# Linear attention: earlier tiles by a running state of feature products in place of squared scores

## The chip, the cores and the metric

The kernel runs on one core of a Trainium2 chip. A core has TensorE (PE; its weight loads are listed as PEld), VectorE (DVE), ScalarE (ACT), GpSimd (POOL) and SyncE (SP), which here only issues DMAs. The engines run their own instruction streams and meet at semaphores. The metric is the device time of one execution in microseconds (us), and less is better.

## The reference, cut to what matters

Three layers follow each other on x of shape [2, 1024, 128]: a linear attention, a feed-forward layer with local attention, an RWKV layer, and the feed-forward layer again. Only the first is changed.

```python
def taylor_exp(x):                      # d = 16
    x2 = (x[..., :, None] * x[..., None, :]).reshape(*x.shape[:-1], d * d) / r2
    return jnp.concatenate([ones, x / rrd, x2 / rd], axis=-1)
...
q = (hidden_states @ Wq).reshape(b, l, N_HEADS, FEAT_DIM)    # 16 heads of 16
k = (hidden_states @ Wk).reshape(b, l, N_HEADS, FEAT_DIM)
v = (hidden_states @ Wv).reshape(b, l, N_HEADS, V_DIM)       # 16 heads of 64
...
```

Each query takes a causal sum over keys, weighted by the product of the feature maps of q and k, divided by the sum of the weights. With s = q.k / 4 the weight is 1 + s + s^2/2 = ((s + 1)^2 + 1) / 2. So it can be had from a score that is squared, or from feature vectors that are multiplied out.

## The kernel before

The first stage (function `linear_attention`) has two blocks. The early block projects x to q and k, splits them into bfloat16 parts, writes these to DRAM (`put_out`, SP) and reads them back stacked for the scores (`gather`, twelve DMAs for one step). It also projects the values: 32 units (`project_values`, L377), 28 in the early block and 4 at the start of the next.

The second block holds eight steps, one for each of 2 batches and 4 groups of 4 heads. A step has 1024 tokens in 8 tiles of 128, and goes over the 36 pairs (j, i) with i <= j, j the tile of the queries and i that of the keys (`UNITS`). For a pair PE makes the scores (L566, 8 matmuls of bfloat16), ACT squares s + 1 (L661), on a diagonal pair DVE adds 1 and masks (L688), and PE weighs the values with the result (L619, 8 matmuls of float32, each a 64-column half of the array). The 1 that the off-diagonal pairs still lack comes from prefix sums of the values (POOL, L532, and PE, L604). For each tile j DVE then divides by the sum (L693, L695, L698), PE turns the result (L581), ACT copies it (L655), and after half a step PE multiplies it by Wo (L588) and DVE adds it to x (L681). PE works in the order of the code, with the scores three pairs ahead. The steps are a loop over pairs of steps (three passes), and the last two steps are written out.

After this stage POOL scales tables for the feed-forward layer (L239) at the end of its queue, all engines meet, and the feed-forward layer begins with a normalisation (L150).

Of the kernel before, what the change touches and what calls it, by code (L numbers as in the profile page):

```python
# [23 lines left out]
UNITS = [(j, i) for j in range(NT) for i in range(j + 1)]  # L24
NU = len(UNITS)

# [23 lines left out]
def shape_constants():  # L50
# [3 lines left out]
    ones = np.ones((P, P), np.float32)  # L54
    m, n = np.arange(P)[:, None], np.arange(P)[None, :]
    causal = (m <= n).astype(np.float32)
    square = np.stack([ident, ident - mean, mean, ones, causal], axis=1)
# [27 lines left out]
def build(nc, t_in, out):  # L85
    nc.disable_value_cache = True
    ctx = ExitStack()
    with ctx:
# [9 lines left out]
        ps = [ctx.enter_context(nc.psum_tensor(f"bank{i}", [P, CH], F32)) for i in range(8)]  # L98
# [9 lines left out]
        ident, centre, mean, ones, causal = (square[:, k, :] for k in range(5))  # L108
# [82 lines left out]
        def add_stream(dve):  # L191

            for c in range(NCH):
# [6 lines left out]
                   lambda e, c: e.wait_ge(a_x, 2 * B * NHG + 2),  # L200
# [60 lines left out]
        linear_attention(nc, t_in, sb, sem, ps, dram, xT, y0, ident, ones, causal, eps_col,  # L261
# [56 lines left out]
def linear_attention(nc, t_in, sb, sem, ps, parts, xT, y0, ident, ones, causal, eps_col,  # L318
# [8 lines left out]
    NS, NA = 3, 4  # L327
    HALF = P // 2
# [4 lines left out]
    stacked, v_copied = sem("a_stacked"), sem("a_v_copied")  # L333
    v_proj, v_by_act, v_by_dve, v_ones = sem("a_v_proj"), sem("a_v_by_act"), sem("a_v_by_dve"), sem("a_v_ones")
    scored, squared, weighed, diagonal = sem("a_scored"), sem("a_squared"), sem("a_weighed"), sem("a_diagonal")
    prefixed, prefix_used = sem("a_prefixed"), sem("a_prefix_used")
    z_in, z_inv, y_out = sem("a_z_in"), sem("a_z_inv"), sem("a_y_out")
    y_turned, y_copied, heads_out = sem("a_y_turned"), sem("a_y_copied"), sem("a_heads_out")
    NIT = B * NHG
    with ExitStack() as stack:  # L340
        def s(name, shape, dt=F32):
            return sb(name, shape, dt, stack)
        v_now = s("v_now", [P, 2, NT, HG, NV])
        values = s("values", [P, B * NT, AH, NV])
        q_stack = s("q_stack", [P, 2, HG, N], BF16)
        k_stack = s("k_stack", [P, 2, HG, N], BF16)

        def gather(sp, it):

            b, hg, side = it // NHG, it % NHG, it % 2  # L350
            if not isinstance(it, int):
                b, hg, side = sp.snap(b), sp.snap(hg), sp.snap(side)
            for qk, st_ in enumerate((q_stack, k_stack)):
                for r, pair in enumerate(PAIRS):
                    src = parts[qk, pair[qk], bass.ds(hg * (HG * AF), HG * AF), bass.ds(b * N, N)]
                    sp.dma_start(st_[r * AF:(r + 1) * AF, bass.ds(side, 1), :, :],
                                 src.rearrange("(h f) n -> f h n", h=HG)).then_inc(stacked, 16)

        def copy_values_of(pool, step, side):
            b, hg = step // NHG, step % NHG  # L360
            pool.tensor_copy(v_now[:, side], values[:, bass.ds(b * NT, NT), bass.ds(hg * HG, HG), :])\
                .then_inc(v_copied, 1)

        wv = s("wv", [P, AH * AV])

        late_by = ["act", "dve", "act", "dve"]
        LATE = len(late_by)
        v_late = {eng: sem("a_v_late_" + eng) for eng in sorted(set(late_by))}

        def take_late(eng, name):  # L370
            for n, by in enumerate(late_by):
                if by == name:
                    take_values(eng, 2 * B * NT - LATE + n, ps[3 + n][:, :], v_late[name])

        def project_values(pe, v, bank):
            b, j = divmod(v // 2, NT)
            pe.matmul(bank, y0[:, b, 1 + j * P:1 + (j + 1) * P], wv[:, (v % 2) * CH:(v % 2 + 1) * CH],  # L377
                      start=True, stop=True).then_inc(v_proj, 1)

        def take_values(eng, v, bank, done):  # L380

            eng.wait_ge(v_proj, v + 1)
            copy = eng.copy if eng is nc.scalar else eng.tensor_copy
            copy(values[:, v // 2, 8 * (v % 2):8 * (v % 2) + 8, 0:AV],
                 bank.rearrange("p (h e) -> p h e", h=8)).then_inc(done, 1)

        with ExitStack() as early:
            wqk = sb("wqk", [P, 2, AH * AF], F32, early)
            part = sb("part", [P, 4, 3, 2, CH], BF16, early)
            rest = sb("rest", [P, 2, CH], F32, early)  # L390
            NQK, NVU = 4 * NCH, 2 * B * NT - LATE


            with nc.Block() as block:
# [23 lines left out]
                @block.gpsimd  # L418
                def _(pool):
                    start["set_constants"](pool)  # L420
                    pool.memset(values[:, :, :, AV:NV], 1.0).then_inc(v_ones, 1)
                    pool.wait_ge(v_ones, 1)
                    pool.wait_ge(v_by_act, NT)
                    pool.wait_ge(v_by_dve, NT)
                    copy_values_of(pool, 0, 0)

                @block.tensor
                def _(pe):
                    start["turn_input"](pe)
                    normalise(pe)  # L430
                    pe.wait_ge(ld_w, 48)
                    pe.wait_ge(ln_done, NCH)

                    def values_of(v):
                        at_least(pe, (v_by_act, v_by_dve)[v % 2], v // 2 - 1)
                        project_values(pe, v, ps[4 + v % 4][:, :])

                    for u in range(NQK):
                        c, g = divmod(u, 4)
                        at_least(pe, r1_done, u - 3)  # L440
                        pe.matmul(ps[u % 4][:, :], wqk[:, g // 2, (g % 2) * P:(g % 2 + 1) * P], y0_chunk(c),
                                  start=True, stop=True).then_inc(proj, 1)
                        values_of(u)
                    for v in range(NQK, NVU):
                        values_of(v)

                @block.scalar
                def _(act):
# [6 lines left out]
                    for u in range(NQK):  # L455
# [3 lines left out]
                        act.copy(part[:, u % 4, 0, (u // 4) % 2, :], ps[u % 4][:, :]).then_inc(p1_done, 1)  # L459
                        if u >= 1:  # L460
                            second(u - 1)
                        if u % 2 == 0:
                            take_values(act, u, ps[4 + u % 4][:, :], v_by_act)
                    second(NQK - 1)
                    for v in range(NQK, NVU, 2):
                        take_values(act, v, ps[4 + v % 4][:, :], v_by_act)

                @block.vector
                def _(dve):
# [6 lines left out]
                    for u in range(NQK):  # L476
                        dve.wait_ge(p1_done, u + 1)
                        at_least(dve, p3_done, u - 1)
                        dve.tensor_tensor(rest[:, u % 2, :], ps[u % 4][:, :], part[:, u % 4, 0, (u // 4) % 2, :],
# [3 lines left out]
                        if u % 2:  # L483
                            take_values(dve, u, ps[4 + u % 4][:, :], v_by_dve)
                    third(NQK - 1)
                    for v in range(NQK + 1, NVU, 2):
                        take_values(dve, v, ps[4 + v % 4][:, :], v_by_dve)


        v_prefix = s("v_prefix", [P, 2, HG, NV])  # L490
        wo_slot = s("wo_slot", [P, 2, D])
        sq = s("sq", [P, NA, HG, P])
# [4 lines left out]
        y_feat = s("y_feat", [P, 2, N])  # L497
        score_bank = ps[0:NS]
        y_bank = ps[3:5]
        turn_bank = ps[5]  # L500
        out_bank = ps[6:8]
        with nc.Block() as block:
            @block.sync
            def _(sp):
                def load_wo(it):
                    sp.wait_ge(stacked, (it + 1) * (16 * 2 * len(PAIRS)))
                    sp.wait_ge(heads_out, it * 2 + 4)
                    hg = it % NHG if isinstance(it, int) else sp.snap(it % NHG)
                    sp.dma_start(wo_slot[:, :, :], t_in["a_wo"][bass.ds(hg * (2 * P), 2 * P), :]
                                 .rearrange("(c p) n -> p c n", p=P)).then_inc(ld_wo, 16)  # L510

                load_wo(0)
                start["load_tables"](sp)
                with sp.Fori(1, NIT) as it:
                    sp.wait_ge(heads_out, it * 2 + 2)
                    gather(sp, it)
                    load_wo(it)

            @block.gpsimd
            def _(pool):  # L520
                def prefix_sums(step, side):
                    uses = step * (NT - 2)
                    if not isinstance(step, int):
                        uses = pool.snap(uses)
                    pool.wait_ge(v_copied, step + 1)
                    for j in range(1, NT - 1):
                        pool.wait_ge(prefix_used, uses + j)
                        before = v_now[:, side, 0]
                        if j > 1:
                            before = v_prefix[:, (j - 1) % 2]  # L530
                            pool.wait_ge(prefixed, uses + j - 1)
# [3 lines left out]
                def next_values(step, side):  # L535
                    pool.wait_ge(heads_out, step * 2 + 2)
                    copy_values_of(pool, step, side)

                prefix_sums(0, 0)
                next_values(1, 1)  # L540
                prefix_sums(1, 1)
                with pool.Fori(1, NIT // 2) as pair:
                    for side in range(2):
                        step = pair * 2 + side
                        next_values(step, side)
# [1061 lines left out]
```

## Time and profile before

| what | value |
|---|---|
| median of three runs | 1402.52 us (1400.33 to 1402.80) |
| profiled execution | 1404.09 us |
| its span, first to last instruction | 1402.2 us |
| PE busy | 1150.9 us (82%) |
| DVE, ACT, POOL busy | 846.7, 855.2, 510.4 us |
| mean granted clock of TensorE | 0.952 |

The page has the busy time of each engine, the clock that TensorE was granted, the queues of the DMAs, and the costliest groups of instructions. A matmul of float32 stands in the trace as two records. The ends of matmuls are modelled and overlap the next one's start, so a price of PE is best read from one start to the next, not from a mean duration. The start of a weight load (PEld) marks the start of a matmul group.

### The profile page before, as it was taken

The numbers are of one execution on the slowest core, as the hardware profiler recorded it, in microseconds if no ns is written. First come the engines' busy times: TensorE is split into PE (matmuls) and PEld (weight loads), VectorE is DVE, ScalarE is ACT, GpSimd is POOL, SyncE is SP. The second block draws the span as 40 slices with busy tenths as digits, with TensorE's granted clock in tenths as the row PEclk, the third lists the DMA queues.
The fourth block names the chain that finished last, engine by engine and source line by source line (L and its number), as shares of the span: only waits on it lengthen the run. The fifth ranks groups of instructions, "written<-read, shape, count | busy, mean of one in ns | idle before, by whom it ended". The sixth has DMA issues, their size and how long they took to land. (4 is left out here: it accounts for less than half of the span.)

```text
span 1402.2 us, 43578 instructions
## 1 busy us (share of the span) xinstructions
PE 1150.9 (82%) x15200; PEld 795.0 (57%) x15200; DVE 846.7 (60%) x1610; ACT 855.2 (61%) x2278; POOL 510.4 (36%) x291
## 2 busy tenths in 40 slices
PE   6779899899986898999989878215798989898985
PEld 3357677677762566666666653101366666666664
DVE  3523223333324877777777745994787777777763
ACT  5435566555553676767767666623467767676774
POOL 0011111111132654554555521841464555545440
PEclk9989999999997999999999998657899999999997
DMA  2851112221001101010110100000110010201001
GB/s 70 214 170 46 32 30 52 52 52 44 14 2 38 32 17 32 15 30 22 30 30 15 30 1 16 0 0 23 31 28 20 16 30 15 53 15 30 15 16 30
DMA packets 32411, 49.37 MB, mean 35 GB/s; under 512 B 4309, under 2 KB 20521, under 8 KB 32041
## 3 DMA queue, kind: packets, MB, share of 16 engines
q1 hardware_dynamic: 32296, 47.70, 13.5%
q8 instruction: 90, 1.47, 0.5%
q14 instruction: 25, 0.20, 0.0%
HBM read 23.57 MB, written 7.34 MB: 22 GB/s over the span
## 5 line engine op out<-in xcount | busy, mean ns | idle before, releaser
L1071 ACT ACTIVATE prob<-bank,neg_max 128x128 f32<-128x128 f32 x512 | 180.2, 385 | 67.5 <-DVE neg_max L1206 67.4
L888 PE MATMUL bank<-wqkv,h 128*128 (+1 forms) x384 | 199.4, 646 | 25.2 <-DVE h L1143 16.2
L1308 POOL TENSOR_TENSOR prob<-prob,p_inv 128x1024 f32<-128x1024 f32 x64 | 121.3, 1896 | 250.9 <-DVE p_inv L1213 250.9
L1295 POOL TENSOR_TENSOR rot_b<-rot_a,rot_b 128x1024 f32<-128x1024 f32 x64 | 151.0, 2360 | 142.1 <-DVE rot_b L1188 142.1
L661 ACT ACTIVATE sq<-bank,eps_col 128x512 f32<-128x512 f32 x288 | 174.7, 699 | 12.4 <-PE bank L566 11.6
L619 PE MATMUL bank<-v_now,sq 128*64 128x65 f32 x3584 | 144.0, 221 | 4.6 <-issue 4.6
L688 DVE SCALAR_TENSOR_TENSOR sq_diag<-sq,square 128x512 f32<-128x512 f32 x64 | 45.3, 709 | 149.6 <-ACT sq L661 149.6
L1301 POOL TENSOR_TENSOR rot_a<-rot_b,qk_scale 128x1024 f32<-128x1024 f32 x64 | 121.7, 1902 | 29.7 <-ACT qk_scale L1061 29.6
L566 PE MATMUL bank<-q_stack,k_stack 96*64 96x128 bf16 x2304 | 116.5, 222 | 19.2 <-ACT sq L661 12.6
L619 PEld LDWEIGHTS bank<-v_now,sq 128*64 128x64 f32 x3584 | 124.6, 138 | 4.8 <-issue 4.8
L532 POOL TENSOR_TENSOR v_prefix<-v_prefix,v_now 128x260 f32<-128x260 f32 x40 | 29.5, 738 | 252.5 <-PE bank L604 252.4
L888 PEld LDWEIGHTS bank<-wqkv,h 128*128 128x128 f32 x384 | 69.8, 201 | 89.4 <-issue 74.3
L1071 ACT ACTIVATION_READ_ACCUMULATOR prob<-bank,neg_max 128x1 f32 x512 | 114.9, 224 | 0.0
L566 PEld LDWEIGHTS bank<-q_stack,k_stack 96*64 96x64 bf16 x2304 | 82.0, 110 | 51.4 <-ACT sq L661 25.2
L1186 DVE TENSOR_TENSOR rot_a<-bank,rot 128x512 f32<-128x512 f32 x128 | 88.4, 691 | 36.2 <-ACT qk_sq L1053 22.3
L1053 ACT ACTIVATE qk_sq<-bank 128x512 f32<-128x512 f32 x128 | 71.3, 625 | 62.2 <-PE bank L888 62.2
L655 ACT COPY y_feat<-bank 128x256 f32<-128x256 f32 x64 | 23.8, 372 | 134.4 <-PE bank L581 134.4
L999 PE MATMUL bank<-hn,w 128*128 128x256 f32 (+1 forms) x384 | 94.0, 397 | 6.9 <-DVE hn L1245 6.6
L999 PEld LDWEIGHTS bank<-hn,w 128*128 128x128 f32 (+1 forms) x384 | 70.9, 186 | 35.1 <-issue 13.7
L925 PE MATMUL bank<-square,rot_a 128*128 128x128 f32 x512 | 77.4, 285 | 14.8 <-POOL rot_a L1301 14.5
L790 ACT ACT_TABLE_LOAD x64 | 82.1, 1283 | 1.1
L937 PE MATMUL bank<-square,prob 128*128 128x128 f32 x512 | 68.1, 276 | 17.1 <-DVE hid L1254 10.6
(135 smaller groups left out, 2638.2 us busy)
## 6 DMA issues: line engine op xcount, KB each, us to landing
v_mix<-v_nat SPq DMA_DIRECT2D x64, 256.0 KB, 3.7
parts_dram<-part SPq DMA_DIRECT2D x16, 384.0 KB, 6.4
q_stack<-parts_dram SPq DMA_DIRECT2D x48, 128.0 KB, 3.8
k_stack<-parts_dram SPq DMA_DIRECT2D x48, 128.0 KB, 4.0
rot<-in_rot SPq DMA_DIRECT2D x2, 1024.0 KB, 6.4
wqkv<-in_wqkv SPq DMA_DIRECT2D x1, 1536.0 KB, 15.9
w<-in_w SPq DMA_DIRECT2D x4, 341.0 KB, 3.6
x_tok<-in_x SPq DMA_DIRECT2D x4, 256.0 KB, 3.9
```

Source lines behind the costliest of these rows:

```text
L566: last = pe.matmul(score_bank[k % NS][r:r + HALF, h * P:(h + 1) * P], k_stack[0:KROWS, side, h, i * P + r:i * P + r + HALF], q_stack[0:KRO ...
L619: last = pe.matmul(y_bank[j % 2][r:r + HALF, h * NV:(h + 1) * NV], a[:, h, r:r + HALF], v_now[:, side, i, h, :], start=(j == 0 and h == 0) ...
L661: act.activation(sq[:, k % NA], score_bank[k % NS][:, :].rearrange("p (h n) -> p h n", h=HG), ACT.Square, bias=eps_col[:, 2:3], scale=0.25 ...
L790: f(*args)
L888: last = pe.matmul(bank[:, :], h[:, par, b, :], wqkv_flat[:, bass.ds(layer1 + k * INNER, INNER)], start=True, stop=True)
L925: last = pe.transpose(turn_bank[k][:, c * P:(c + 1) * P], rot_a[:, b, k * INNER + c * P:k * INNER + (c + 1) * P], ident)
L999: last = pe.matmul(hid_bank[c][0:m, k * BP:(k + 1) * BP], w1[:, k * HID + c0:k * HID + c0 + m], hn[:, :], start=True, stop=True, skip_grou ...
L1071: last = act.activation(prob[:, b, hd, :], sim_bank[half][:, hh * P:(hh + 1) * P], ACT.Exp, bias=neg_max[:, b, half, hh:hh + 1], accum_out ...
L1186: dve.tensor_tensor(ra, x, tab(k, 0, DH), ALU.mult)
L1295: pool.tensor_tensor(rot_b[:, b, :], rot_a[:, b, :], rot_b[:, b, :], ALU.add)\
L1301: pool.tensor_tensor(rot_a[:, b, :].rearrange("p (h d) -> p h d", d=DH), rot_b[:, b, :].rearrange("p (h d) -> p h d", d=DH), qk_scale[:, b ...
L1308: pool.tensor_tensor(prob[:, b], prob[:, b], p_inv[:, b, :].unsqueeze(2).to_broadcast([P, HEADS, P]), ALU.mult)\
```

## The change

The second block is rewritten. Only the diagonal pairs (64 tiles n, eight steps of eight) still go through scores and squares. For everything that lies before a tile, a state is kept: for each head the sum over earlier keys of (features of the key) times (value and a 1). The features are the products of the 17 numbers (1, x/2) with each other, each unordered pair once: 17 x 9 = 153, since 17 places on a ring are reached by 9 steps. Of these 126 go to a main tile and 27 to a rest tile of 32 columns (`features`, L424 in the new file: two products with two SBUF inputs each, 4 x 126 and 4 x 27 wide, one input repeated 9 times, the other read as overlapping rows of 9).

A tile now has: on POOL the key features; on DVE the query features, the mask and the division; on PE the scores of its own tile (4 matmuls, full width), its own weighing (8), the product with the state (8, and 4 for the rest), the update of the state (8, and 4 of 32 columns), five transposes of the query features, two of the result; on ACT copies of the state (390 wide), of the turned features (512 and 128) with the weights of the products as a scale, the copy of the result and the square. Results of one tile share a single pair of PSUM banks. The values and the token-major q and k are projected for one batch at a time: 24 units in the early block, and 24 more between the fourth and the fifth step (`n == ALL // B - 1`). Nothing is looped; Wo is loaded once; `gather` for a step is issued when the scores of the step two before it are done.

```diff
-UNITS = [(j, i) for j in range(NT) for i in range(j + 1)]
-NU = len(UNITS)
...
+        def features(eng, main, rest_, x, done):
+            lead = [list(d) for d in x.ap][:-1]
+            for out, (lo, hi) in zip((main, rest_), PARTS_OF):
+                own = x[:, :, lo:hi].unsqueeze(3).to_broadcast([P, HG, hi - lo, REACH])
+                reach = bass.AP(tensor=x.tensor, offset=x.offset + lo, ap=[*lead, [1, hi - lo], [1, REACH]])
+                out = out[:, :, 0:(hi - lo) * REACH].rearrange("p h (i d) -> p h i d", d=REACH)
+                last = eng.tensor_tensor(out, own, reach, ALU.mult)
+            last.then_inc(done, 1)
...
-                        pool.tensor_tensor(v_prefix[:, j % 2], before, v_now[:, side, j], ALU.add)\
-                            .then_inc(prefixed, 1)
...
+                    pool.wait_ge(x_wrapped, b * NT + j + 1)
+                    made = keys_with(n) - 1
+                    at_least(pool, updated, made - 1)
+                    x = x_ext[:, j, 1, hg * HG:(hg + 1) * HG, :]
+                    features(pool, feat_k[:, made % 2], rest_k[:, made % 2], x, fk_in)
...
+                def own_tile(n):
+                    s_, j, hg = place(n)
+                    pe.wait_ge(masked, n + 1)
+                    at_least(pe, y_out, n)
...
+                def earlier_tiles(n):
...
+                    pe.wait_ge(f_main_out, i)
+                    pe.wait_ge(state_out, keys_with(n - 1))
...
+                    for h in range(HG):
+                        for r in range(0, P, HALF):
+                            pe.matmul(y_of(h)[r:r + HALF], f_main[:, side, h, r:r + HALF], st[:, h, :],
+                                      start=False, stop=False, skip_group_check=True)
+                    pe.wait_ge(f_rest_out, i)
...
+                def update(n):
...
+                    pe.wait_ge(fk_in, made + 1)
+                    at_least(pe, state_out, made)
...
+                    own_tile(n)
+                    earlier_tiles(n)
+                    update(n)
+                    turn_features(n + 1)
+                    turn_y(n - 1)
+                    if n + 2 < ALL:
+                        scores(n + 2)
+                    if j in (5, 6):
+                        output(2 * s_, j - 5)
+                    if j in (1, 2):
+                        output(2 * s_ - 1, j - 1)
+                    if n == ALL // B - 1:
...
+                        for v in range(UNITS_B):
+                            if v >= 4:
+                                tokens_taken(pe, 1, v - 4)
+                            project_tokens(pe, 1, v, token_bank[v % 4])
...
+                    take_state(n)
+                    take_main(n + 1)
+                    take_rest(n + 1)
+                    copy_y(n - 1)
+                    square(n + 2)
...
+                    mask_own(n + 1)
+                    last = n == ALL // B - 1
+                    if not last:
+                        query_features(n + 2)
...
+                    normalise_tile(n)
```

PE before, the end of tile j = 3 and the beginning of tile j = 4 of a step (ISA is a register instruction that a loop needs; `sq` the squared scores, `v_now` the values, `square` holds the identity and the ones):

```order
L566 MATMUL bank<-q_stack,k_stack 64x128 x8
L613 ISA
L619 MATMUL bank<-v_now,sq_diag 64x65 x8
L596 ISA
L602 ISA
L604 MATMUL bank<-v_prefix,square 64x260 x2
L563 ISA
L566 MATMUL bank<-q_stack,k_stack 64x128 x8
L615 ISA
L619 MATMUL bank<-v_now,sq 64x65 x8
```

PE of the change, one whole tile inside a step (`f_main` and `f_rest` are the turned query features, `feat_k` and `rest_k` the key features, L661 and L665 turn the query features of the next tile, L673 the result of the tile before, L595 makes scores two tiles ahead):

```order
L607 MATMUL bank<-values,sq_diag 64x65 x8
L624 MATMUL bank<-state,f_main 64x65 x8
L630 MATMUL bank<-state,f_rest 64x130 x4
L644 MATMUL bank<-values,feat_k 64x65 x8
L649 MATMUL bank<-values,rest_k 32x65 x4
L661 MATMUL bank<-square,feat_q 128x128 x4
L665 MATMUL bank<-square,rest_q 128x128
L673 MATMUL bank<-square,y_tok 128x128 x2
L595 MATMUL bank<-q_stack,k_stack 128x128 x4
```

The pair of scores and weighing that came once for each (j, i) comes once for each tile, and nine kinds of matmul with four widths of the array stand in its place.

DVE before, one tile (mask, sum, reciprocal, division):

```order
L688 SCALAR_TENSOR_TENSOR sq_diag<-sq,square 128x512 [waits a_squared]
L693 TENSOR_SCALAR z_sum<-bank 128x4 [waits a_weighed]
L695 RECIPROCAL z_rec<-z_sum 128x4 [waits a_z_in]
L698 TENSOR_TENSOR y_tok<-bank,z_rec 128x256 [waits a_y_turned,a_z_inv]
```

DVE of the change, one tile (mask of the next tile, query features of the tile after that, then the division of this one):

```order
L785 SCALAR_TENSOR_TENSOR sq_diag<-sq,square 128x512 [waits a_y_summed,a_squared]
L424 TENSOR_TENSOR feat_q<-x_ext 128x4x126 [waits a_f_rest_turned,a_x_wrapped]
L424 TENSOR_TENSOR rest_q<-x_ext 128x4x27
L803 TENSOR_SCALAR z_sum<-bank 128x4 [waits a_y_summed]
L805 RECIPROCAL z_rec<-z_sum 128x4 [waits a_z_in]
L808 TENSOR_TENSOR y_tok<-bank,z_rec 128x256 [waits a_y_turned,a_z_inv]
```

The division stands behind the mask and two feature products of later tiles, where before it stood behind one mask.

## Rows read from the trace of the kernel before

**Rows 1.** Order of time, both ends of the second block (start, duration, engine, line).
```profile
72.39 0.38 SPq L509 DMA_DIRECT2D wo_slot<-in_a_wo  x1
...
80.82 0.64 PE L619 MATMUL bank<-v_now,sq_diag 128*64 128x65 f32 x16
...
415.48 1.13 PE L588 MATMUL bank<-y_feat,wo_slot 128*128 128x512 f32 x2
...
420.61 1.28 ACT L157 ACT_TABLE_LOAD   x1 [3.11 <-PEq L502]
```

**Rows 2.** SP's waits at the early block's end (total us, times, longest).
```profile
SPq L416 <- DMA parts_dram<-part: 6.2, 1, 6.2
```

**Rows 3.** Order of time, two pairs (j, i) one after the other on PE.
```profile
405.45 0.28 PEld L566 LDWEIGHTS bank<-q_stack,k_stack 96*64 96x64 bf16 x8
...
405.67 0.55 PEld L619 LDWEIGHTS bank<-v_now,sq 128*64 128x64 f32 x16
...
406.14 0.28 PEld L566 LDWEIGHTS bank<-q_stack,k_stack 96*64 96x64 bf16 x8
```

**Rows 4.** Order of time, a turn of the result between two pairs.
```profile
409.64 0.55 PEld L619 LDWEIGHTS bank<-v_now,sq 128*64 128x64 f32 x16
...
410.26 0.20 PEld L581 LDWEIGHTS bank<-square,y_tok 128*128 128x128 f32 x2
...
410.63 0.25 PEld L566 LDWEIGHTS bank<-q_stack,k_stack 96*64 96x64 bf16 x8 [0.17 <-issue]
...
410.81 0.37 ACT L655 COPY y_feat<-bank 128x256 f32<-128x256 f32 x1 [2.61 <-PE bank L581]
...
411.08 3.00 ACT L661 ACTIVATE sq<-bank,eps_col 128x512 f32<-128x512 f32 x5
```

**Rows 5.** Feed-forward layer: eight transposes; first and last of 48 matmuls of 64x64.
```profile
560.65 0.98 PEld L925 LDWEIGHTS bank<-square,rot_a 128*128 128x128 f32 x8 [0.39 <-issue]
...
568.95 0.27 PE L910 MATMUL bank<-kT,qT 64*64 64x64 f32 x1
...
569.88 0.27 PE L914 MATMUL bank<-kT,qT 64*64 64x64 f32 x2
```

**Rows 6.** One of two records of a 512-wide float32 matmul, idle in brackets.
```profile
57.31 0.19 PEld L377 LDWEIGHTS bank<-wv,y 128*128 128x128 f32 x1 [0.24 <-issue]
```

**Rows 7.** Order of time, the last mask and division of the stage on DVE.
```profile
414.12 0.69 DVE L688 SCALAR_TENSOR_TENSOR sq_diag<-sq,square 128x512 f32<-128x512 f32 x1 [4.63 <-ACT sq L661]
...
415.60 0.16 DVE L693 TENSOR_SCALAR z_sum<-bank 128x4 f32<-128x4 f32 x1 [0.79 <-PE bank L619]
...
416.10 0.42 DVE L698 TENSOR_TENSOR y_tok<-bank,z_rec 128x256 f32<-128x256 f32 x1
```

**Rows 8.** Order of time, DVE beside POOL, with two SBUF inputs and with one.
```profile
404.56 2.65 POOL L239 TENSOR_TENSOR rot<-rot,gains 128x512 f32<-128x512 f32 x3
...
406.50 1.27 DVE L688 SCALAR_TENSOR_TENSOR sq_diag<-sq,square 128x512 f32<-128x512 f32 x1 [4.06 <-ACT sq L661]
...
567.15 1.90 POOL L1308 TENSOR_TENSOR prob<-prob,p_inv 128x1024 f32<-128x1024 f32 x1 [4.76 <-DVE p_inv L1213]
...
567.27 0.69 DVE L1186 TENSOR_TENSOR rot_a<-bank,rot 128x512 f32<-128x512 f32 x1 [0.19 <-issue]
```

**Rows 9.** Groups of POOL by form (busy, mean ns of one).
```profile
L1295 POOL TENSOR_TENSOR rot_b<-rot_a,rot_b 128x1024 f32<-128x1024 f32 x64 | 151.0, 2360 | 142.1 <-DVE rot_b L1188 142.1
...
L1550 POOL TENSOR_TENSOR r_ev<-r_ex,r_rkv 128x1024 f32<-128x1024 f32 x8 | 27.8, 3492 | 18.8 <-ACT r_ex L1433 18.8
...
L239 POOL TENSOR_TENSOR rot<-rot,gains 128x512 f32<-128x512 f32 x4 | 5.1, 1273 | 0.0
```

**Rows 10.** Idle PE at the start of a loop's pass, one of several.
```profile
170.25 0.41 PE L566 MATMUL bank<-q_stack,k_stack 96*64 96x128 bf16 x8 [2.55 <-issue]
```

**Rows 11.** PE, PEld, DVE, ACT, POOL busy, clock, DMA; by stretch.
```profile
320.00:400.00 80.00, 74.86 (x1814) 60.57 (x1810) 25.31 (x67) 47.03 (x87) 14.38 (x17) 1.00 0.12 26
400.00:480.00 80.00, 59.66 (x658) 34.45 (x654) 43.03 (x78) 36.79 (x98) 32.11 (x23) 0.89 0.09 24
```

More of the change, by code:

```diff
@@ L107, in build @@
         identB = sb("identB", [P, P], BF16)
-        ident, centre, mean, ones, causal = (square[:, k, :] for k in range(5))
+        ident, centre, mean, weight, causal = (square[:, k, :] for k in range(5))
         cols = sb("cols", [P, COLS])
@@ L380, in take_values @@
[L380 to L385, printed above, removed]
+                    sp.dma_start(st_[r * AF:(r + 1) * AF, it % 2, :, :],
+                                 parts[qk, pair[qk], hg * (HG * AF):(hg + 1) * (HG * AF), b * N:(b + 1) * N]
+                                 .rearrange("(h f) n -> f h n", h=HG)).then_inc(stacked[it % 2], 16)
@@ L513, in _ @@
+                gather(sp, 1)
                 start["load_tables"](sp)
-                with sp.Fori(1, NIT) as it:
-                    sp.wait_ge(heads_out, it * 2 + 2)
+                for it in range(2, NIT):
+                    sp.wait_ge(scored, (it - 1) * NT)
                     gather(sp, it)
-                    load_wo(it)
             @block.gpsimd
             def _(pool):
[L521 to L531, printed above, removed]
-                        pool.tensor_tensor(v_prefix[:, j % 2], before, v_now[:, side, j], ALU.add)\
-                            .then_inc(prefixed, 1)
@@ L535, in next_values, with key_features @@
[L535 to L545, printed above, removed]
-                        prefix_sums(step, side)
+                def key_features(n):
+                    s_, j, hg = place(n)
+                    if j == NT - 1:
+                        return
+                    b = s_ // NHG
+                    pool.wait_ge(x_wrapped, b * NT + j + 1)
[3 more added lines that the diff above has]
+                    features(pool, feat_k[:, made % 2], rest_k[:, made % 2], x, fk_in)
@@ L550, in _, with scores @@
             def _(pe):
[L551 to L563 removed]
+                def scores(n):
+                    s_, j, hg = place(n)
+                    if j == 0:
+                        pe.wait_ge(stacked[s_ % 2], (s_ // 2 + 1) * (16 * 2 * len(PAIRS)))
+                    at_least(pe, squared, n - 1)
+                    for h in range(HG):
+                        last = pe.matmul(score_bank[n % 2][:, h * P:(h + 1) * P],
+                                         k_stack[0:KROWS, s_ % 2, h, j * P:(j + 1) * P],
+                                         q_stack[0:KROWS, s_ % 2, h, j * P:(j + 1) * P],
+                                         start=True, stop=True, skip_group_check=True)
+                    last.then_inc(scored, 1)
@@ L632, in _ @@
-                for n in range(LATE):
-                    if n == 3:
-                        for k in range(NS):
-                            scores(0, 0, 0, k)
-                    project_values(pe, 2 * B * NT - LATE + n, ps[3 + n][:, :])
-                for name in sorted(v_late):
-                    pe.wait_ge(v_late[name], late_by.count(name))
-                with pe.Fori(0, NIT // 2 - 1) as pair:
-                    for side in range(2):
-                        attend(pe.snap(pair * 2 + side), side, False)
@@ new lines, in turn_y, with output @@
+                def turn_y(n):
+                    if n < 0:
+                        return
+                    pe.wait_ge(y_out, n + 1)
+                    at_least(pe, y_copied, n)
+                    for c in range(2):
+                        last = pe.transpose(turn_at[:, c * P:(c + 1) * P], y_tok[:, n % 2, c * P:(c + 1) * P], ident)
+                    last.then_inc(y_turned, 1)
+                def output(g, c):
+                    if g < 0:
+                        return
+                    s_, half = divmod(g, 2)
+                    if c == 0:
+                        pe.wait_ge(ld_wo, 16)
+                        pe.wait_ge(y_copied, s_ * NT + (half + 1) * (NT // 2))
+                        at_least(pe, a_x, g)
+                    last = pe.matmul(out_bank, wo[:, 2 * (s_ % NHG) + c, :],
+                                     y_feat[:, c, half * CH:(half + 1) * CH], start=(c == 0), stop=(c == 1))
+                    if c == 1:
+                        last.then_inc(heads_out, 1)
@@ new lines, in copy_y @@
+                def copy_y(n):
+                    if n < 0:
+                        return
+                    s_, j, hg = place(n)
+                    act.wait_ge(y_turned, n + 1)
+                    at_least(act, heads_out, 2 * (s_ - 1) + j // (NT // 2) + 1)
+                    act.copy(y_feat[:, :, j * P:(j + 1) * P], turn_at.rearrange("p (c n) -> p c n", c=2))\
+                        .then_inc(y_copied, 1)
+                square(0)
+                square(1)
+                for n in range(ALL):
+                    take_state(n)
[3 more added lines that the diff above has]
+                    square(n + 2)
+                    if n == ALL // B - 1:
+                        for v in range(0, UNITS_B, 2):
+                            take_tokens(act, 1, v, token_bank[v % 4])
```

455 lines of the change are left out of this document (253 added, 202 removed).

## The prediction

> **What bounds the kernel now.** I read the busy times by stretch first, then the stage in order of time. The second block runs from 72.4 to 420.6 us, 348 us of a span of 1402.2 [rows 1]; what lies behind it is not touched. Inside it PE is busy 74.9 of 80 us at clock 1.00, with DVE at 25 and POOL at 14 [rows 11], so PE's order of work sets the time. A step takes (415.48 - 80.82) / 8 = 41.8 us [rows 1]. Its unit is the pair (j, i): 0.69 us from one to the next, 0.22 for the scores and 0.47 for the weighing [rows 3]. The 36 pairs are 24.8 us of the step. The other 17 are turns, prefix sums, output and waits at the diagonals. The reader should see that a turn costs more than its two transposes: the weighing ahead of it takes 0.62 instead of 0.47, and the turn 0.37 [rows 4]. I take 0.15 us for each change of the width of the array from this.
>
> The early block ends when SP has waited 6.2 us for the parts to land in DRAM [rows 2]. The change leaves these DMAs alone, and takes four units off PE there, so I keep 72.4.
>
> **The price of a tile on PE after.** All from one start to the next:
> - scores, 4 full-width in place of 8 half-width matmuls, the same columns: 0.22 [rows 3].
> - own weighing, state product, update, each 8 matmuls like the weighing: 3 x 0.47 = 1.41 [rows 3].
> - rest of the state product: 4 matmuls of 64 x 64 are 8 records of 130 columns, 1040 in all. The 48 records of 64 x 64 in the feed-forward layer (16 each of 64, 128 and 64 columns, 4096 in all) take 0.93 us from the first start to the last and 1.2 to the last end [rows 5]. At that pace 0.24 to 0.30: 0.27.
> - rest of the update: 8 records of 65 columns in tiles 32 wide, which no row shows. At the pace of the weighing (1040 columns in 0.47) it is 0.24; half of that if four tiles run at once, 0.47 if only one does. I take 0.24, from the nearest row.
> - seven transposes at 0.98 / 8 = 0.12 [rows 5]: 0.86.
> - output: 4 matmuls of two records, each 0.19 + 0.24 = 0.43 [rows 6], over 8 tiles: 0.43.
> - width changes: two are certain (into the weighing, into the transposes), three more possible (64 x 64 in and out, 32). At 0.15 each 0.30 to 0.75; I take 0.45.
>
> Sum 3.88 us. The first tile of a step has no state product (-0.74), the last no update (-0.71), and five transposes fall away (-0.60): a step is 8 x 3.88 - 2.05 = 29.0 us if PE never waits.
>
> **The chain through DVE.** All tiles share one pair of result banks, so the next weighing waits for the division, and that now stands on DVE behind a mask and two feature products. I count from the end of the four feature transposes. ACT hears of them about 0.3 us later (two transposes begun at 410.26, 0.24 long, copy at 410.81) [rows 4]. It copies 512 (0.60), 128 (about 0.15) and 256 (0.27) wide and then squares: 0.60 is a fifth of 3.00, 0.27 the distance from copy to square [rows 4]. The square ends at about 2.0. Mask 0.69 [rows 7], to 2.7. Features: 504 elements at the mask's price of 512, 0.69, and 108 at about 0.2, to 3.6. Division from 415.60 to 416.52, 0.92 [rows 7], to 4.5, and PE at 4.6. PE wants it one tile later, after the rest transpose, a turn, scores, output and a width change (0.12 + 0.24 + 0.22 + 0.43 + 0.15 = 1.16) and a slot of 3.88: at 5.04. There is 0.45 us of slack, so the chain alone doesn't bind. ACT has about 2.1 us of work in a slot, DVE 2.7.
>
> A rule of the Trainium skill speaks against 0.69 for the features: the page Vector Engine (DVE) Microarchitecture Reference (section 5.2, Measured stream behaviour on trn2) says that a port keeps full rate only for runs of adjacent words that start on an 8-byte boundary, with 1.30 ns per column for runs at odd words against 1.05. Half of the overlapping rows of 9 start at an odd word, so by the Trainium skill the features cost at most 612 x 0.25 ns = 0.15 us more per tile (an estimate), and if all of it came onto the path the time would be 10 us longer. No row of this trace has such rows.
>
> **The chain through POOL.** DVE and POOL exclude each other where DVE reads two SBUF operands: the mask that started at 406.50 took 1.27 us instead of 0.69, and ended 0.56 after POOL's products did (404.56 + 2.65); a product with one operand in PSUM took 0.69 while POOL ran [rows 8]. Mask and features are of the first kind, the division is not. POOL's key features cost 1.27 for 504 elements, by the product of 512, and 0.41 for 108, at (2360 - 1273) / 512 = 2.12 ns per element and 0.18 fixed [rows 9]: 1.68 us a tile. Together 0.69 + 0.9 + 1.68 = 3.27 us of exclusive work in a slot of 3.88. POOL starts when an update is reported, about 0.3 us before the point from which I counted, and ends at 1.4; DVE uses the port from 2.0 to 3.6; the next POOL product is due at 3.6. They abut. Tiles with an output and without differ by 0.86 us, so some collide. A collision costs up to 1.27, less 0.45 of slack: 0.8. I take three in eight tiles: 2.4 us a step, to 31.4. Bounds: none (29.0), or all eight (35.4).
>
> **The remainder of the stage.** Start: the four late value units go (from 72.4 to the first weighing it was 8.4 us [rows 1]). What is left is scores, square and mask, about 3 us, and 3 more for a first tile without work in flight and at the cold clock: 6. The batch break is new and exposed: PE waits there for the last division, then projects 24 units of 0.86, 20.6 us, which ACT and DVE keep up with (about 0.6 each, in turn); draining and refilling about 3.4: 24. The end is as before, 5.1 (415.48 to 420.61) [rows 1]. The loop's restarts, 2.55 us in the row [rows 10], go; similar gaps may come while the tables load, so I book nothing. POOL scales its tables (12 products) after the last key features and is done before the last tile is out; uncovered it would cost a few us. `gather` has a whole step, 31 us, for twelve DMAs.
>
> Sum: 72.4 + 6 + 8 x 31.4 + 24 + 5.1 = 358.7, against 420.6: 61.9 us less. The profiled execution took 1404.1, its span 1402.2; the median shown is 1402.5, 1.6 below. I forecast 1402.5 - 62 = 1340.5, say 1340.
>
> **Rivals.**
> - PE alone sets the time: no collisions, and the 32-wide matmuls at 0.12 with two width changes. Step 29.0 - 8 x 0.27 = 26.8 to 29.0, the time 1304 to 1321. For it: the chain's slack of 0.45. Against: the abutting uses of the port. Chance 0.17.
> - The port binds in every tile: step 35.4, 32 us more, 1372; with five width changes and 32-wide tiles one at a time (slot 4.41, step +4.2) at most 1406, though a longer slot also gives the port more room. For it: 3.27 of 3.88 us. Chance 0.25, mostly below 1395.
> - Slower: POOL's products over runs of 9 are dear. The break-even is a step of (420.6 - 72.4 - 35.1) / 8 = 39.1 us, 4.9 a tile on the mean; with DVE's 1.6 that needs 3.3 us of POOL, 5.4 ns per element. The dearest product in the trace costs 3492 / 1024 = 3.4 ns [rows 9], which gives 2.1 us plus the fixed parts, about 2.4, and no loss. At 4.0 us of POOL, a tile is 5.6, a step 45, the time 1340 + 8 x 13.6 = 1449. The Trainium skill's page SBUF — State Buffer (section SBUF: two separate sides) has the exclusion work both ways, the later engine blocked for the whole instruction; by that the 3.4 ns would be POOL waiting for DVE and not a dear product, which no row here shows. Chance 0.09, since the other two forms there cost 2.3 and 2.5 ns per element, fixed part included.
> - Slower: the clock. It was 1.00 (2.4 GHz) where PE was busy 74.9 of 80 us and 0.89 on the mean, so partly at 1.2 GHz, in the stretch with 59.7 of 80 [rows 11]. PE would be busy some 29.0 of 31.4 us, like the former. If it fell, PE's 232 us would double, and a quarter of the stage at 1.2 GHz takes the gain away; half gives 1456. Chance 0.05.
>
> **The numbers.** My case (1321 to 1357) has 0.42. Cases below 1306 hold about 0.05 and above 1395 about 0.16, so the range is 1306 to 1395. Faster by over 0.2% (what a measurement of this kernel can tell from no change): 0.42 + 0.17 + 0.25 = 0.84; within 0.2% 0.02; slower 0.14.
>
> **What would show it.** Right: tiles 3.9 to 4.2 us apart inside a step, with short waits of PE before the weighing for the division; features on DVE near 0.7, on POOL near 1.3; masks or features of 1.2 to 2 us where POOL runs; 21 to 25 us of projections in the middle; the second block near 286 us. Wrong: key features above 2 us; a granted clock below 0.9 in the stage; transposes or 32-wide matmuls well above 0.12 and 0.24; a wait for stacked scores; the early block longer than 72.4.

## The result and the profile after

The changed kernel took 1361.65 us at the median of four runs (1356.68 to 1363.7), the kernel before 1401.42 in the same runs (1397.91 to 1402.8): a ratio of 0.9715, 95% interval 0.9682 to 0.9747. It is faster by 40 us, where 62 were forecast. The profiled execution took 1363.7 us, its span is 1361.9.

The changed stage itself came out close to the forecast: its end was forecast for 358.7 us. Both its ends in order of time, for the changed kernel (start, duration, engine, line):

```profile
72.01 0.38 SPq L556 DMA_DIRECT2D a_wo<-in_a_wo  x1
...
75.28 0.70 PE L607 MATMUL bank<-values,sq_diag 128*64 128x65 f32 x8 [1.49 <-DVE sq_diag L785]
...
353.12 1.95 PE L685 MATMUL bank<-y_feat,a_wo 128*128 128x512 f32 x4 [0.51 <-issue]
...
356.08 1.28 ACT L159 ACT_TABLE_LOAD   x1 [3.06 <-PEq L553]
```

Against [rows 1] the stage ends at 356.08 instead of 420.61 us, 64.5 us earlier. The span is only 40.3 us shorter, so 24 us went back in code that the diff does not touch. One tile on PE, from one weighing to the next, answers to [rows 3, 4]:

```profile
153.97 0.69 PE L607 MATMUL bank<-values,sq_diag 128*64 128x65 f32 x16
154.49 0.64 PE L624 MATMUL bank<-state,f_main 128*64 128x65 f32 x16
155.06 0.45 PE L630 MATMUL bank<-state,f_rest 64*64 64x130 f32 x8
155.44 0.69 PE L644 MATMUL bank<-values,feat_k 128*64 128x65 f32 x16
156.05 0.32 PE L649 MATMUL bank<-values,rest_k 128*32 128x65 f32 x8
156.31 0.66 PE L661 MATMUL bank<-square,feat_q 128*128 128x128 f32 x4
156.80 0.27 PE L665 MATMUL bank<-square,rest_q 128*128 128x128 f32 x1
156.91 0.38 PE L673 MATMUL bank<-square,y_tok 128*128 128x128 f32 x2
157.13 0.39 PE L595 MATMUL bank<-q_stack,k_stack 96*128 96x128 bf16 x4
```

The next weighing starts at 157.45, so a tile without an output takes 3.48 us with no wait in it. The windows of an ordinary step (columns as in [rows 11]) show PE as the busiest by far, at full clock:

```profile
110.00:141.00 31.00, 29.16 (x555) 22.69 (x555) 17.86 (x50) 17.05 (x38) 9.72 (x14) 1.00 0.35 52
```

PE's waits between 75 and 356 us (total us, times, longest):

```profile
PE bank L607 <- DVE y_tok L808: 12.1, 17, 2.1
PE bank L624 <- issue: 2.6, 1, 2.6
PE bank L607 <- DVE sq_diag L785: 1.5, 1, 1.5
```

And the prices on DVE and POOL in that stretch (busy us, mean ns, idle before), which answer to [rows 7 to 9]:

```profile
L785 DVE SCALAR_TENSOR_TENSOR sq_diag<-sq,square 128x512 f32<-128x512 f32 x64 | 45.2, 706 | 99.4 <-ACT sq L753 99.4
L424 DVE TENSOR_TENSOR feat_q<-x_ext 128x504 f32<-128x504 f32 x56 | 39.4, 704 | 0.0
L424 DVE TENSOR_TENSOR rest_q<-x_ext 128x108 f32<-128x108 f32 x56 | 16.3, 291 | 0.0
...
L424 POOL TENSOR_TENSOR feat_k<-x_ext 128x504 f32<-128x504 f32 x54 | 57.9, 1072 | 158.5 <-PE bank L649 158.4
```

The features of 504 elements cost about what the mask of 512 costs, and the means lie close to the medians (0.692, 0.677 and 0.264 us on DVE), so few were held up.

**Where the 24 us went.** Behind the stage the lead over the kernel before is 64.5 us until the first feed-forward call enters its loop, and then shrinks by about 5 us at each of five passes to 39 us; from there it stays. DVE in order of time at the first restart of that loop:

```profile
496.27 1.28 DVE L1333 TENSOR_REDUCE neg_max<-bank 128x4 f32<-128x512 f32 x2
500.46 0.28 DVE L1269 COPY h<-y 64x256 f32 x1 [2.91 <-issue]
500.77 0.29 DVE L1270 COPY h<-y 64x256 f32 x1
```

PE meanwhile:

```profile
501.37 2.07 PE L1015 MATMUL bank<-wqkv,h 128*128 x2 [3.13 <-DVE h L1270]
```

DVE stands still for 2.91 us with nothing that it waits for, and PE 3.13 us behind it. In the kernel before, DVE goes on without a gap at the same place:

```profile
560.99 1.28 DVE L1206 TENSOR_REDUCE neg_max<-bank 128x4 f32<-128x512 f32 x2
562.19 0.35 DVE L1142 COPY h<-y 64x256 f32 x1
```

The DMA queues of two passes, 552 to 660 us (packets, MB, share), show what moves at that time:

```profile
q1 hardware_dynamic: 1674, 2.88, 10.6%
q14 instruction: 10, 0.08, 0.3%
```

Ten packets of 8 KB of instructions are fetched in two passes. In the same window of the kernel before none stands in q14. These packets start at the same count of DVE's own instructions in each pass (register and semaphore instructions counted), for instance some 34 places behind the branch and exactly 128 after that, so the stream is DVE's and a packet holds 128 places. The loop has 284. Counted this way, which is good to a place or two, in the kernel before it lies in three packets and ends about 70 places short of the third one's end; in the changed kernel, whose attention code ahead of it is longer, it also lies in three but ends about 6 short. That gave a theory to test: the 24 us are not the cost of what was added, but of where it left the loop.

### The profile page after: what moved, and what is told of

It is laid out like the page before. It is cut to its first block and busy times, and to the rows that moved or that the text cites. A ratio compares the mean times of both kernels' runs of the same rounds, so it can differ in the third digit from the quotient of the medians.

```text
span 1361.9 us, 36517 instructions
## 1 busy us (share of the span) xinstructions
PE 1109.6 (81%) x12344; PEld 743.1 (55%) x12344; DVE 894.3 (66%) x1731; ACT 802.9 (59%) x2230; POOL 547.2 (40%) x369
## 5 line engine op out<-in xcount | busy, mean ns | idle before, releaser
L1015 PE MATMUL bank<-wqkv,h 128*128 (+1 forms) x384 | 208.4, 672 | 39.3 <-DVE h L1270 31.3
L1015 PEld LDWEIGHTS bank<-wqkv,h 128*128 128x128 f32 x384 | 72.4, 208 | 108.1 <-issue 92.6
L424 POOL TENSOR_TENSOR feat_k<-x_ext 128x504 f32<-128x504 f32 x56 | 59.9, 1070 | 158.5 <-PE bank L649 158.4
L729 ACT COPY state<-bank 128x390 f32<-128x390 f32 x56 | 27.2, 485 | 105.5 <-PE bank L649 105.5
L1333 DVE TENSOR_REDUCE neg_max<-bank 128x4 f32<-128x512 f32 x128 | 81.8, 680 | 0.0
L1052 PEld LDWEIGHTS bank<-square,rot_a 128*128 128x128 f32 x512 | 57.0, 142 | 41.3 <-issue 19.1
L1206 ACT ACTIVATE c_sq<-bank 128x256 f32<-128x256 f32 x32 | 12.3, 383 | 113.7 <-PE bank L1106 113.7
L1299 DVE COPY v_nat<-bank 128x512 f32<-128x512 f32 x64 | 44.3, 692 | 50.8 <-PE bank L1015 49.4
L1322 DVE TENSOR_REDUCE ss<-qk_sq 128x16 f32<-128x1024 f32 x64 | 77.5, 1210 | 0.1
```

What stands on the lines that cost most here:

```text
L1015: last = pe.matmul(bank[:, :], h[:, par, b, :], wqkv_flat[:, bass.ds(layer1 + k * INNER, INNER)], start=True, stop=True)
L1052: last = pe.transpose(turn_bank[k][:, c * P:(c + 1) * P], rot_a[:, b, k * INNER + c * P:k * INNER + (c + 1) * P], ident)
L1322: dve.tensor_reduce(ss[:, b, 0, :], qk_sq[:, :].rearrange("p (h d) -> p h d", d=DH), AX.X, ALU.add).then_inc(S["ss_in"], 1)
L1333: dve.tensor_reduce(neg_max[:, b, half, :], sim_bank[half][:, :].rearrange("p (h n) -> p h n", n=P), AX.X, ALU.max, negate=True).then_inc( ...
```

## The experiments

**The loop's place.** The edit in four kernels, with n = 64, 24 and 48 in the changed kernel and 64 in the kernel before; DVE is idle there until 17.5 us (from here on the numbers of lines differ by a few between the kernels):

```diff
+        spare = sb("spare", [P, 64])
...
+                    for k in range(64):
+                        dve.memset(spare[:, k:k + 1], 0.0)
                     normalise(dve)
```

> The changed kernel with 64 one-column memsets ahead of VectorE's first normalisation, where VectorE has nothing to do until 17.5 us. They move every later VectorE instruction 64 places on, half of one 8 KB instruction packet (128 places). Theory, place of the loop: in the changed kernel VectorE's 284-instruction loop of the first feed-forward call ends 6 places short of the end of a packet and its first packet is fetched anew on each pass; moved by 64 places it ends mid-packet like the same loop of the kernel before, so no packet is fetched in the passes, the 3.1 us waits of TensorE on the tile h are gone and the time is 1335 to 1340 us. Rival, the loss comes with the larger program, the wait order or the buffers: the passes stay at 53 to 54 us and the time at 1358 to 1365 us.

> The same with 24 memsets. Place of the loop: the first call's loop now spans four packets (pays as before, about 25 us) and the second call's loop ends 5 places short of the end of a packet, as the first one does in the changed kernel, so it pays too: about 1386 us, with packets fetched in the passes of both calls. Rival: 1358 to 1365 us.

> The same with 48 memsets. Place of the loop: the first call's loop lies within three packets and is free of fetches, the second call's spans four and pays about 25 us in its place: about 1361 us, with the fetches and the waits in the second call alone. Rival: the same 1358 to 1365 us, with the waits still in the first call.

> The kernel before with 64 such memsets. Place of the loop: its first feed-forward loop comes to stand within a packet where the changed kernel's stands, its passes go from 48.8 to about 54 us and the time to about 1427 us. Rival: 1398 to 1405 us, no change.

Two more, to see whether memsets as such cure it and how near the end is too near (n = 128 and 112):

> The changed kernel with 128 memsets ahead of VectorE's stream: every later instruction stands a whole 8 KB packet on, so at the same place within its packet as in the changed kernel. Place of the loop: the first call's passes are back at 53 to 54 us and the time at 1358 to 1365 us. Rival, any memsets or the moved buffers cure it: passes of 48.6 us and 1333 to 1340 us.

> The same with 112 memsets: the first call's loop ends 22 places short of its packet's end instead of 6, and still lies in three packets. If only the last places of a packet count (the next packet is asked for a little ahead of its use), it is clean: 1333 to 1340 us. Rival, a loop of three packets pays wherever it ends in the second half of the last: about 1360 us.

The mean pass of each call's loop, from its branches in the traces, and the median times. "Left" is the places left in the loop's last packet, to a place or two:

```
kernel            first call: packets, left, pass   second: packets, left, pass   time us
before            3   70   48.8                     3   92   48.8                 1401.4
before + 64       3    7   51.4                     3   28   48.9                 1414.2
changed           3    6   53.8                     3   29   48.8                 1361.65
changed + 128     3    6   52.8                     3   29   48.9                 1358.9
changed + 112     3   22   48.8                     3   45   48.8                 1337.2
changed + 64      3   70   48.7                     3   93   48.9                 1335.9
changed + 48      3   86   48.8                     4  109   54.8                 1369.9
changed + 24      4  110   54.7                     3    5   52.4                 1384.2
```

Every pass of 51 us and more stands where the loop spans four packets or ends some 5 to 7 places short of its third; every other one takes 48.7 to 48.9. The cost moved to the second call with 48, came in both with 24, was back with 128, and came into the kernel before. With 64 the restart reads, for DVE:

```profile
495.62 1.28 DVE L1336 TENSOR_REDUCE neg_max<-bank 128x4 f32<-128x512 f32 x2
496.81 0.34 DVE L1272 COPY h<-y 64x256 f32 x1
```

The 2.91 us are gone, and so are q14's packets between 552 and 660 us; on the page's list of queues it falls from

```profile
q14 instruction: 57, 0.47, 0.1%
```

for the changed kernel to

```profile
q14 instruction: 32, 0.26, 0.1%
```

for the one with 64. The rival, that the loss came with the larger program, the order of waits or the buffers, falls with 128 and 112, which differ in 16 memsets and by 22 us. The size was less even than expected. The kernel before lost 12.1 us (ratio 1.0099, 1.007 to 1.0127) and not 25, the one with 48 paid 34 and not 25. With 24 both calls together paid 48 where 50 were expected. The lost time of a pass is 2.6 to 6 us and not one constant. Why a loop that just fits its third packet is fetched anew was not tried; that the next packet is asked for ahead and displaces the first is only argued.

With the loop out of the way the change is worth 1335.9 against 1402.15 us, a ratio of 0.954 (0.9514 to 0.9565). All further kernels carry the 64 memsets and are compared with 1335.9.

**The division ahead of the features.** What stays of a step's waits is y_tok. The edit on DVE:

```diff
                     last = n == ALL // B - 1
+                    normalise_tile(n)
                     if not last:
                         query_features(n + 2)
...
-                    normalise_tile(n)
```

> The changed kernel moved by 64 places, with VectorE's division of a tile (z_sum, z_rec, y_tok) issued ahead of the query features two tiles on instead of behind them. Theory: TensorE's work sets the step, but for its waits on y_tok (12.1 us over the 64 tiles of the changed kernel), which last because 0.95 us of features stand ahead of the division in VectorE's queue. Those waits fall below 3 us, an ordinary step goes from 30.6 to about 29.3 us and the time from 1336 to 1325 to 1328 us. Rival: the features then come late for TensorE's transposes and the wait only changes its name; the step stays at 30.4 to 30.8 us and the time at 1333 to 1339 us.

1329.9 us (1326.96 to 1334.2, ratio 0.9507, 0.9487 to 0.9526), 6 us better. The interval overlaps a little with that of the kernel without the reorder (0.9514 to 0.9565), so the gain rests on the traces as much as on the times. PE's waits in the stage:

```profile
PE bank L610 <- DVE y_tok L811: 4.1, 13, 0.5
PE bank L647 <- issue: 2.3, 1, 2.3
```

Between theory and rival, nearer to the theory: the waits fall from 12 to 4.1 us (not below 3), an ordinary step from 30.65 to 29.8 us (not 29.3: waits of 0.46 and 0.17 us ahead of its first two weighings remain), and the stage ends 8.3 us earlier in the profiled runs. It is the fastest complete kernel of the study.

**GpSimd's part.** The key features cut to one product in nine:

```diff
-                    features(pool, feat_k[:, made % 2], rest_k[:, made % 2], x, fk_in)
+                    features(pool, feat_k[:, made % 2], rest_k[:, made % 2], x, fk_in, REACH if made < 2 else 1)
```

> The changed kernel moved by 64 places, in which GpSimd makes one product in nine of the key features from the third tile on (the others are left as they were; this part of the computation is left out). Theory that neither GpSimd nor a shared port binds: a step stays at 30.4 to 30.8 us and the time at 1333 to 1339 us. Rival, the prediction's term of collisions between GpSimd and VectorE (2.4 us per step): a step falls to about 28.3 us and the time to about 1317 us.

> The kernel with the division ahead of the features, with one key product in nine on GpSimd from the third tile on (the others are left out). In that order VectorE's features meet GpSimd's in most tiles and took 0.88 and 0.70 us on the mean instead of 0.70 and 0.29. Theory, this lies beside TensorE's work: with few keys they fall to about 0.70 and 0.30 us and the step stays at 29.8 us, the time at 1327 to 1332 us. Rival, the meetings took back part of the reorder's gain: the step falls to about 29.3 us and the time below 1326 us.

In the order of the changed kernel: 1335.8 us against 1335.9, an ordinary step of 30.65 in both, so there neither GpSimd nor the port binds. At one place they did, right behind the batch break. With full products a feature product of DVE and the second weighing of the fifth step read

```profile
228.31 1.50 DVE L425 TENSOR_TENSOR feat_q<-x_ext 128x504 f32<-128x504 f32 x1
231.06 0.69 PE L610 MATMUL bank<-values,sq_diag 128*64 128x65 f32 x16 [2.13 <-DVE y_tok L811]
```

and with few keys

```profile
225.47 0.68 DVE L425 TENSOR_TENSOR feat_q<-x_ext 128x504 f32<-128x504 f32 x1
227.22 0.69 PE L610 MATMUL bank<-values,sq_diag 128*64 128x65 f32 x16
```

The tile there went from 4.68 to 2.68 us, 2.0 us once in the stage, too little to stand out in times that spread over 6 to 8 us. With the division first DVE and GpSimd meet more often; DVE and POOL in that order, full products:

```profile
L425 DVE TENSOR_TENSOR feat_q<-x_ext 128x504 f32<-128x504 f32 x56 | 49.3, 880 | 0.0
L425 DVE TENSOR_TENSOR rest_q<-x_ext 128x108 f32<-128x108 f32 x56 | 39.3, 702 | 0.0
L425 POOL TENSOR_TENSOR feat_k<-x_ext 128x504 f32<-128x504 f32 x54 | 64.2, 1190 | 135.1 <-PE bank L652 134.9
```

and with few keys:

```profile
L425 DVE TENSOR_TENSOR feat_q<-x_ext 128x504 f32<-128x504 f32 x56 | 39.0, 696 | 0.0
L425 DVE TENSOR_TENSOR rest_q<-x_ext 128x108 f32<-128x108 f32 x56 | 17.3, 309 | 0.0
```

DVE got 0.18 + 0.39 us a tile back, and the time stayed: 1328.5 (1326.29 to 1330.54) against 1329.9, the step 29.8 in both. Collisions are real, but PE's waits of 0.1 us and more in that stage name no feature product: the features are done before PE needs them.

**Less work for PE.** The matmuls of L630 and L649 are dropped:

```diff
-                            last = pe.matmul(bank[r:r + HALF, 2 + p, 0:PAIR * NV], f_rest[rows, side, r:r + HALF],
...
-                        last = pe.matmul(state_bank[REST * h:REST * (h + 1), at:at + NV],
```

> The changed kernel moved by 64 places, without TensorE's products of the last 27 features with the state and of the last 27 key features with the values (that part of the computation is left out; their transposes, copies and products on the other engines stay). TensorE's work sets the step: 0.38 us and 0.25 us less on 56 tiles, about 35 us, so 1300 to 1306 us and a step near 26.2 us. Rival, the round through the state's copy or VectorE's queue sets it: at most 15 us are gained, TensorE's waits grow by the rest, and the time is 1321 us or more.

> The kernel with the division ahead of the features, without TensorE's products of the last 27 features and key features (left out as before). Where the division stood behind the features, leaving these out gave back 22.5 of 35 us, and TensorE's waits on y_tok grew from 12 to 35 us. Theory, those waits are the place of the division in VectorE's queue: with the division first they stay below 12 us and the time is 1294 to 1300 us. Rival, the round from the weighing through VectorE and back is too long for a tile of 2.9 us in either order: waits near 35 us, 1310 us or more.

1313.4 us in the old order: 22.5 of the expected 35 us, between the two cases, and PE's wait shows where the others went:

```profile
PE bank L610 <- DVE y_tok L800: 34.7, 31, 2.2
```

With the division first, 1287.4 us, 42.5 below 1329.9, and

```profile
PE bank L610 <- DVE y_tok L800: 8.1, 21, 0.4
```

So PE's work sets the time down to a tile of 2.7 us (one without an output), if DVE's queue has the division ahead of the features; behind them, the division is the next bound. The time lies below the expected 1294 to 1300 us, since a tile without a wait falls by 0.78 us (3.47 to 2.69) and not by the 0.64 that the two rests took from start to start. The other 0.14 came from their neighbours:

```profile
114.57 0.64 PE L627 MATMUL bank<-state,f_main 128*64 128x65 f32 x16
115.04 0.64 PE L641 MATMUL bank<-values,feat_k 128*64 128x65 f32 x16
115.60 0.66 PE L653 MATMUL bank<-square,feat_q 128*128 128x128 f32 x4
```

The state product takes 0.47 us here, 0.57 with the rests; the update 0.56 instead of 0.61. On 56 tiles 0.78 us are 44; 4.0 more of waits (8.1 against 4.1) leave 40, and the stage ends 39.1 us earlier in the profiled runs.

## Why the prediction was right, and where it was wrong

- **Early block and start.** 72.4 was 72.01; the start of 6 us was 3.3 (72.01 to 75.28).
- **The price of a tile** held: 3.88 less the output's 0.43 is 3.45, and it took 3.48; with an output 4.31 was 4.39. The tiles of a step lie by turns 3.5 and 4.4 us apart, and not 3.9 to 4.2 as the signs of being right had it. Inside a tile the width changes have no rows of their own. The three products of 64-wide matmuls took 0.52, 0.57 and 0.61 from start to start where I had 0.47, the rest of the state product 0.38 instead of 0.27, the 32-wide rest 0.26 instead of 0.24, transposes 0.82 instead of 0.86, scores 0.32 instead of 0.22. Leaving out the two rests gave their neighbours 0.10 and 0.05 us back, so the width changes around them cost about 0.15 together.
- **The chain through DVE** was sized well: from the end of the feature transposes to the weighing that follows the division 4.22 us (156.97 to 161.19) where I had 4.6. What failed is the slack of 0.45 us, which I took against the mean tile. The weighing at 161.19 stands behind two tiles without an output, and these take 0.86 us less than two mean tiles: 5.04 less 0.86 is 4.18, shorter than the chain. The last tile of a step, which has no update and fewer transposes, leaves less still. There PE waits, 12.1 us in all, in an ordinary step 1.29 us ahead of its first weighing and 0.20 ahead of its sixth.
- **"Three of eight tiles collide", 2.4 us a step**, is the term that failed within the stage. DVE lost about 0.5 us a step in all, from the means above their medians (8 x 0.014 + 7 x 0.027 + 7 x 0.027), and none of it lengthened an ordinary step: 30.65 us with few keys too. They abut, as I had counted: POOL's products start at 156.55, DVE's features end at 155.9. Only right behind the batch break did a collision reach PE, 2.0 us once. Two errors of the prediction cancel in part: 2.4 us of collisions that did not come, and 1.5 of waits for the division that it had at nothing. 29.0 + 1.5 is 30.5, measured 30.65, forecast 31.4.
- **Batch break**: 24 was 23.3 (24.52 and 4.68 between the tiles there, less the usual 3.42 and 2.47), the collision's 2.0 us among them.
- **The loop's restarts**: the prediction let them go, said that similar gaps might come, and put these at nothing. They came: four steps were longer than an ordinary one, by 9.1 us in all. Three gaps of PE there are "issue" like [rows 10] (2.63, 1.16 and 1.27 us). The 1.43 us of the fifth step hold no gap, but the granted clock was 0.50 (1.2 GHz) from 231 to 234 us, right after PE had waited the 2.1 us for that y_tok, and an update that takes 0.61 us elsewhere took 1.07. In the first step it was 0.50 from 75 to 80 and from 91 to 94 us, the second time right after the gap of 2.63; its 4.7 us were not taken apart further.
- **POOL's price** was 1.07 instead of 1.27 us for 504 elements; the rival of dear products falls. So does the clock's: 1.00 in ordinary steps. Its sign, a granted clock below 0.9, came in the first step alone (0.87 from 75 to 110 us).
- **The sum**: 72.0 + 3.3 + 8 x 30.65 + 23.3 + 9.1 + 3.2 = 356.1 us, against 358.7 forecast; the 3.2 are what is left to the end, where I had 5.1. That the sum is so close is partly luck: what I had too much (0.4 us in the early block, 2.7 at the start, 6.0 in the steps, 0.7 at the break, 1.9 at the end) stands against the 9.1 that I had at nothing.
- **"What lies behind it is not touched"** is the step that failed. The code is not touched, but its place is, and the first feed-forward loop paid 25.7 us for that (1361.65 less 1335.9). Without it the forecast of 1340 would have been 4 us too high, and the time within the main case (1321 to 1357), which it missed. It lay in the range only because that was wide for another reason, the port, and that was luck.

By the Trainium skill's page Vector Engine (DVE) Microarchitecture Reference (section 5.2, Measured stream behaviour on trn2) runs that start at odd words cost 1.30 ns per column instead of 1.05, from which the prediction estimated at most 0.15 us more per tile. The trace shows no such surcharge: 504 elements took 0.677 us at the median, less than the mask's 0.692 for 512, and the 396 elements between the two products 0.413 us, 1.04 ns each. The Trainium skill's page SBUF — State Buffer (section SBUF: two separate sides) has the exclusion work both ways. With the division first, POOL's products grew from 1.07 to 1.19 us as DVE's did from 0.70 to 0.88, which agrees.

## What to carry to other kernels

When a change lengthens an engine's code ahead of a loop, look at that loop too: idle "issue" right behind its branch and instruction packets in every pass are the sign. Empty instructions, where the engine idles, move the loop, and their number matters: 64 and 112 cured it here, 128 changed nothing, 24 put both loops in a bad place and cost 23 us more, 48 the second one and cost 8. Compare two versions only after that, or the place decides the verdict. Take a chain's slack against the shortest round that it meets and not the mean one, and put first in a queue what the bounding engine waits for.

## What was unexpected of the hardware

A loop of 284 DVE instructions runs a pass in 48.8 us or in 51 to 55, by its place within packets of 128 alone: 22 places short of the end of its third packet cost nothing, some 5 to 7 short cost 2.6 to 5 us in each pass, and a fourth packet about 6. Straight code had its own gaps: PE stopped for 2.63 us in the first step, in a window of which 75 to 110 us read

```profile
75.00:110.00 35.00, 31.05 (x549) 25.09 (x549) 17.73 (x49) 16.51 (x36) 10.17 (x15) 0.87 0.86 198
```

with DMA busy for 0.86 of the time; the tables `rot` and the stacks for the scores were among its loads. That PE's instruction packets stood behind these was not tried.
